# The top-ten attention layer as one straight program: sixteen heads on 128 queries per group, keys of three groups made first

**Profiler page.** One profiled execution on the slowest core, in us unless ns is written; L12 is line 12 of the kernel. 1 busy time (PEld: TensorE's weight loads), 2 busy tenths in 40 slices (PEclk: granted clock), 3 DMA queues, 4 the chain that ended last, 5 costly groups with the idle time before them and its releaser, 6 DMA issues. The chain is left out here.

```text
span 1509.5 us, 32870 instructions
## 1 busy us (share of the span) xinstructions
PE 1284.1 (85%) x13030; PEld 1034.2 (69%) x13030; DVE 690.9 (46%) x1458; ACT 627.5 (42%) x1554; POOL 428.9 (28%) x569
## 2 busy tenths in 40 slices
PE   3899999973699999991666649999999999968997
PEld 1566666652599999980444437888888888755665
DVE  3576777774130000003665335554546454235666
ACT  1444545420355445530222206554645555425442
POOL 5223335165000000003333264342433433142200
PEclk9999999985799999995777769999999999989999
DMA  9900000012599999976000000000000000000000
GB/s 348 399 2 2 2 2 2 2 57 76 196 345 325 330 323 335 321 251 219 22 28 28 1 1 1 2 1 2 2 1 1 2 2 1 1 0 2 16 16 30
DMA packets 83313, 139.49 MB, mean 92 GB/s; under 512 B 5344, under 2 KB 63712, under 8 KB 83040
## 3 DMA queue, kind: packets, MB, share of 16 engines
q1 hardware_dynamic: 78816, 128.07, 24.2%
q0 software_dynamic: 3072, 8.39, 1.6%
q10 hardware_dynamic: 1280, 1.01, 0.2%
HBM read 108.36 MB, written 29.10 MB: 91 GB/s over the span
## 5 line engine op out<-in xcount | busy, mean ns | idle before, releaser
L1344 ACT ACTIVATE w_ca<-scores,fc1b 128x128 f32<-128x128 f32 x312 | 113.9, 367 | 138.9 <-PE scores L1300 118.9
L873 ACT ACTIVATE reg<-scores 128x1024 f32<-128x1024 f32 x96 | 93.0, 1021 | 144.2 <-PE scores L663 143.9
L1300 PEld LDWEIGHTS scores<-reg 128*128 128x128 f32 x1248 | 147.6, 194 | 4.6 <-issue 2.6
L1300 PE MATMUL scores<-reg 128*128 128x128 f32 x1248 | 148.0, 278 | 2.1 <-issue 1.1
L943 DVE TENSOR_REDUCE reg<-scores 128x8 f32<-128x1024 f32 x96 | 113.0, 1219 | 63.2 <-PE scores L653 63.1
L1310 PE MATMUL bank<-reg,w_ca 128*128 128x256 f32 x624 | 141.1, 379 | 0.3 <-DVE small L1358 0.3
L1797 ACT ACTIVATE reg<-reg,mx 128x128 f32<-128x128 f32 x256 | 99.2, 389 | 83.1 <-DVE mx L1977 82.8
L1886 POOL TENSOR_TENSOR reg<-reg,rden 128x512 f32<-128x512 f32 x64 | 66.7, 1042 | 211.4 <-DVE rden L1982 211.4
L1367 DVE TENSOR_TENSOR reg<-bank,reg 128x256 f32<-128x256 f32 x39 | 16.6, 424 | 239.4 <-PE bank L1310 227.1
L1310 PEld LDWEIGHTS bank<-reg,w_ca 128*128 128x128 f32 x624 | 115.6, 190 | 14.5 <-DVE small L1358 0.3
L1713 PE MATMUL scores<-reg 128*128 128x128 f32 x1024 | 122.4, 279 | 0.5 <-ACT reg L1820 0.5
(11 more groups left out here) (251 smaller groups left out, 2345.0 us busy)
## 6 DMA issues: line engine op xcount, KB each, us to landing
reg<-in_fc SPq DMA_DIRECT2D x78, 1024.0 KB, 7.5
expert_rows<-reg SPq DMA_DIRECT2D x36, 480.0 KB, 14.7
reg<-expert_rows SPq DMA_DIRECT2D x39, 128.0 KB, 6.0
expert_rows<-reg SPq DMA_DIRECT2D x39, 128.0 KB, 6.8
xres<-in_x SPq DMA_DIRECT2D x1, 2048.0 KB, 11.7
ctxr<-in_ctx SPq DMA_DIRECT2D x1, 2048.0 KB, 8.5
w_l<-in_w_l SPq DMA_DIRECT2D x2, 1024.0 KB, 12.1
out<-xres SPq DMA_DIRECT2D x8, 256.0 KB, 2.2
```

The costliest lines, as they stand in the source:

```text
L873: ins = nc.scalar.activation(PT2[:, t % 2, 2 * half:2 * half + 2, :, :, :].rearrange("p r s c q -> p (r s c q)"), scores4[:, 2 * half:2 * ...
L1300: ins = nc.tensor.matmul(S[n % 4][:, 0:P], up_w8[j % 2][:, c, f * P:(f + 1) * P], xbT[:, j % 2, c, :], start=(c == 0), stop=(c == C - 1))
L1344: nc.scalar.activation(h1[:, j % 2, f, :], S[n % 4][:, 0:P], ACT.Gelu, bias=fc1b[:, bass.ds(e * FC + f, 1)]).then_inc(M["fc1_free"], 1)
```

**Timings so far.**

| what | before |
|---|---|
| time, median of three | 1512.86 us |
| profiled execution, its own time | 1511.3 us |
| span of the profiled execution | 1509.5 us |
| mean granted clock of TensorE | 0.92 of full speed |
| PE busy | 1284.1 us (85%) |
| DVE busy | 690.9 us (46%) |
| ACT busy | 627.5 us (42%) |
| POOL busy | 428.9 us (28%) |

**Reference program.**

```python
def _L1_xattn_ref(base_hidden, scaffold_hidden, in_proj_w, in_proj_b, out_w, out_b, score_w, score_b):
    scores = jnp.einsum('bnd,d->bn', base_hidden, score_w[0]) + score_b[0]
    _, topk_idx = jax.lax.top_k(scores, TOPK)
    sparse_hidden = jnp.take_along_axis(base_hidden, topk_idx[:, :, None], axis=1)
    ...
    q = (sparse_hidden @ Wq.T + bq).reshape(B, TOPK, H, dh).transpose(0, 2, 1, 3)
    k = (scaffold_hidden @ Wk.T + bk).reshape(B, -1, H, dh).transpose(0, 2, 1, 3)
    v = (scaffold_hidden @ Wv.T + bv).reshape(B, -1, H, dh).transpose(0, 2, 1, 3)
    logits = jnp.einsum('bhqd,bhkd->bhqk', q, k) * scale
    attn = jax.nn.softmax(logits, axis=-1)
    o = jnp.einsum('bhqk,bhkd->bhqd', attn, v).transpose(0, 2, 1, 3).reshape(B, TOPK, D)
    attn_out = o @ out_w.T + out_b
    return base_hidden.at[jnp.arange(B)[:, None], topk_idx].set(attn_out)
```

**Change tried.** The block ahead of the loop, the loop and the last body become one block with no barrier inside. The keys and values of groups 0 to 2 are made at its start; those of group 3 are made between the work of the other groups. Keys and queries are written by ACT in two copies by head parity, as the attention of the first layer has them. Scores are made once for the maxima (`scores`) and once more with the keys on partitions (`scores_turned`), after the maxima were subtracted in the queries' spare rows; the exponential is taken on the turned scores, and division comes after the products. The rows are gathered with one semaphore for each batch, two groups ahead. POOL no longer copies the context or the rows, nor scales probabilities; its gains for the third layer follow its gathers at once.

```diff
-        with nc.Fori(0, G - 1) as g:
-            best_tokens(g, False)
-        best_tokens(G - 1, True)
+            @block.gpsimd
+            def _(pool):
+                for g in range(G):
+                    if g >= 2:
+                        pool.wait_ge(M["taken"], 2 * GB * (g - 1))
+                    for j in range(GB):
+                        for k in range(2):
+                            nc.gpsimd.indirect_dma_start(picked[:, g % 2, j, k, :], None, ys_dram,
+                                                         bass.IndirectOffsetOnAxis(pick_row[:, k, g * GB + j:g * GB + j + 1], 0))\
+                                .then_inc(ld_pick[g * GB + j], 16)
+                pool.wait_ge(ld["l2"], 16 * 6)
+                for w, gain in ((wq2, "ln1"), (wkv2, "ln1"), (wg2, "ln2"), (wu2, "ln2")):
+                    for c in range(C):
+                        nc.gpsimd.tensor_scalar(w[:, c, :], w[:, c, :], col(gain, c), None, ALU.mult)
...
+                def scores(g):
...
+                    for s in range(2):
+                        for c in range(C):
+                            for j in range(GB):
+                                for r in range(4):
+                                    ins = nc.tensor.matmul(S[r][mine(j), (2 * s + c) * P:(2 * s + c + 1) * P],
+                                                           tok_Q[tok_rows(r), g % 2, s, c, mine(j)],
+                                                           tok_K[tok_rows(r), g % 3, s, c, keys_of(j)], start=True, stop=True)
+                    ins.then_inc(M["s_full"], 1)
...
+                def scores_turned(g):
+                    pe.wait_ge(M["sub_ok"], g + 1)
+                    for s in range(2):
+                        for c in range(C):
+                            for j in range(GB):
+                                for r in range(4):
+                                    a0 = (2 * s + c) * P + j * R
+                                    ins = nc.tensor.matmul(S[r][:, a0:a0 + R], tok_K[tok_rows(r), g % 3, s, c, keys_of(j)],
+                                                           tok_Q[tok_rows(r), g % 2, s, c, mine(j)], start=True, stop=True)
+                    ins.then_inc(M["st_full"], 1)
...
+                for g in range(2):
+                    turn_ctx(0, g)
+                    turn_ctx(1, g)
+                    keys(0, g)
+                    keys(1, g)
+                    values(0, g)
+                    values(1, g)
+                score_rows(0)
+                turn_ctx(0, 2)
+                turn_ctx(1, 2)
+                chosen_rows(0)
+                keys(0, 2)
+                keys(1, 2)
+                queries(0)
+                values(0, 2)
+                values(1, 2)
+                scores(0)
+                for g in range(G):
+                    if g > 0:
+                        put_back(g - 1)
+                    maxima_turned(g)
+                    if g + 1 < G:
+                        score_rows(g + 1)
+                    scores_turned(g)
+                    if g + 1 < G:
+                        chosen_rows(g + 1)
+                    if g == 1:
+                        turn_ctx(0, 3)
+                        turn_ctx(1, 3)
+                    if g == 2:
+                        values(0, 3)
+                        values(1, 3)
+                    products(g)
+                    if g + 1 < G:
+                        queries(g + 1)
+                    if g == 1:
+                        keys(0, 3)
+                        keys(1, 3)
+                    rows_out(g)
+                    if g + 1 < G:
+                        scores(g + 1)
+                put_back(G - 1)
...
+                nc.vector.memset(tok_max, 0.0)
+                nc.vector.memset(tok_V[:, :, :, :, :], 0.0).then_inc(M["pad_ok"], 1)
...
+                take(0)
+                scored(0)
+                choose(0)
+                take(1)
+                scored(1)
+                for g in range(G):
+                    maxima(g)
+                    if g > 0:
+                        replace(g - 1)
+                    subtract(g)
+                    if g + 1 < G:
+                        choose(g + 1)
+                    if g + 2 < G:
+                        take(g + 2)
+                    divide(g)
+                    if g + 2 < G:
+                        scored(g + 2)
+                    out_rows(g)
+                replace(G - 1)
```

More of the change, by code:

```diff
@@ L206, in build @@
         stored = sem("stored")
-        ld_picked = sem("ld_picked")
+        ld_pick = [sem(f"ld_pick{b}") for b in range(B)]
         up_in = [sem("up_in0"), sem("up_in1")]
@@ L221, in build @@
                  "stats_mid", "rstd_mid", "mid_ok",
-                 "row_stats", "rows_ok", "chosen_ok", "rows_at", "totals", "tables"]
+                 "row_stats", "rows_ok", "chosen_ok", "rows_at", "totals", "tables", "put_full"]
         M = {n: sem(n) for n in names}
@@ L1371, in build @@
         end_turn()
[L1374 to L1447, removed]
@@ L1449, in build @@
-        J_choose = Jobs(["row"])
+        tok_K = view(0, [3, 2, C, NT])
+        tok_V = view(6144, [3, GB, H, 2 * DH])
+        tok_P = view(12288, [4, 2, C, P])
+        picked = view(14336, [2, GB, 2, D])
+        tok_cT = view(18432, [C, NT])
+        colb = view(19456, [GB, P])
+        chosen_T = view(19968, [2, 3 * P])
+        gat = view(20736, [GB, R])
+        yo = view(20864, [D])
+        tok_oT = view(21120, [C, P])
+        tok_rd = view(21376, [C * P])
+        tok_max = view(21632, [C * P])
@@ new lines, in build @@
+        score, scoreb, n_above, n_tied, place, keep = [view(21888 + B * k, [B]) for k in range(6)]
+        w_ca_flat = w_ca[:, :, :].rearrange("p c n -> p (c n)")
+        tok_Q = w_ca_flat[:, 0:1024].rearrange("p (k s c n) -> p k s c n", k=2, s=2, c=C)
+        junk = w_ca_flat[:, 1024:2048].rearrange("p (k n) -> p k n", k=8)
+        tok_bias = out_bias[:, 0, :]
+        tok_bv = tok_rd
+        KV = ["hc0", "hc1", "k0", "k1", "v0", "v1"]
+        in_turn = [("bias", 0)] + [(n, g) for g in (0, 1) for n in KV]
@@ new lines, in build @@
+        in_turn += [("row", 0), ("hc0", 2), ("hc1", 2), ("xg", 0), ("k0", 2), ("k1", 2), ("q", 0), ("v0", 2), ("v1", 2)]
+        for g in range(G):
+            if g + 1 < G:
+                in_turn += [("row", g + 1), ("xg", g + 1)]
+            in_turn += {1: [("hc0", 3), ("hc1", 3)], 2: [("v0", 3), ("v1", 3)]}.get(g, [])
+            if g + 1 < G:
+                in_turn += [("q", g + 1)]
+            in_turn += {1: [("k0", 3), ("k1", 3)]}.get(g, [])
+            in_turn += [("y", g)]
+        tok_at = {n: (k % 2, k // 2) for k, n in enumerate(in_turn)}
@@ new lines, in build, with tok_claim, tok_done, tok_moved @@
+        assert len(tok_at) == len(in_turn)
+        tok_bank = [banks[5], banks[7]]
+        tok_full, tok_free = [M["b_full"], M["c_full"]], [M["b_free"], M["c_free"]]
+        def tok_claim(pe, n):
+            h, k = tok_at[n]
+            if k > 0:
+                pe.wait_ge(tok_free[h], k)
+            return tok_bank[h]
+        def tok_done(n):
+            return tok_full[tok_at[n][0]]
+        def tok_moved(n):
+            return tok_free[tok_at[n][0]]
+        def tok_await(eng, n):
+            h, k = tok_at[n]
+            eng.wait_ge(tok_full[h], k + 1)
+            return tok_bank[h]
@@ L1450, in build, with tok_await_moved, tok_rows, mine @@
+        def tok_await_moved(eng, n):
+            h, k = tok_at[n]
+            eng.wait_ge(tok_free[h], k + 1)
+        def tok_rows(r):
+            return slice(32 * r, 32 * r + 32)
+        def mine(j):
+            return slice(j * R, (j + 1) * R)
+        def keys_of(j):
+            return slice(j * P, (j + 1) * P)
         with nc.Block(no_gpsimd_drain=True) as block:
@@ L1452, in _ @@
             def _(sp):
+                for b in range(GB):
+                    sp.wait_ge(ld_pick[b], 32)
                 sp.dma_start(mask2, A["mask"].rearrange("b q k -> q b k")).then_inc(ld["mask"], 16)
@@ new lines, in _, with ctx_copy, keys, values @@
+            @block.scalar
+            def _(act):
+                def ctx_copy(c, g):
+                    bank = tok_await(act, (f"hc{c}", g))
+                    if g > 0:
+                        tok_await(act, ("v1", g - 1))
+                    nc.scalar.activation(tok_cT[:, c, :], bank[:, :], ACT.Copy).then_inc(tok_moved((f"hc{c}", g)), 1)
+                def keys(m, g):
+                    bank = tok_await(act, (f"k{m}", g))
+                    if g == 3:
+                        act.wait_ge(M["st_full"], 1)
+                    for s in range(2):
+                        ins = nc.scalar.activation(tok_K[:, g % 3, s, m, :], bank[:, :], ACT.Identity,
+                                                   scale=head_scale[:, s:s + 1], bias=qk_bias[:, 1, s, m:m + 1])
+                    ins.then_inc(tok_moved((f"k{m}", g)), 1)
+                def values(v, g):
```

(162 more changed lines are left out.)

216 lines of the change are left out of this document (97 added, 119 removed).

**Outcome.** Faster: a run takes 2.8% less time than it did.

The changed kernel takes 1469.1 us (median of four, 1468.16 to 1469.91), the kernel before 1512.47 us beside it. The ratio is 0.9715, with a 95% interval of 0.9699 to 0.9732: 43 us less.

A forecast was written before the change was run, and what follows sets the result against it. No engine was the bound, but a chain of groups kept apart by barriers. Scores from 726 us, 96 us for four groups, 5 and 4 more end the layer near 832 instead of 885: 53 us less, 1460 us (1438 to 1484).

The forecast's parts named there:

- No engine is the bound; groups are a chain, with an idle block ahead: Layer before the change: engines pass one group round, barriers stop the next; 41.4 us a body, 30 us ahead nearly without PE.
- 726 was forecast: Start of group 0's scores in the changed layer, 44 us in, after three groups' preparation, bias, first choice and queries.
- 11 us a group for preparation: First block of the changed layer: PE's turning, keys and values, estimated at 11 us for each of three groups.
- POOL's gains run until 884 us and end the layer late: Last body before the change: POOL's gains run until 884.1 us; in the changed kernel they run early and hidden.
- 24 us a group: Changed layer's chain from scores to output rows and hand-overs, without a barrier: 24 us a group, 96 us for four.
- 5 us for group 3's keys and values: Changed layer, after the first block: keys and values of group 3 add 5 us to the four groups' 96 us.
- 4 for the last rows: End of the changed layer: the last rows add 4 us.
- first and turned scores: Within each group's chain: scores of 128 instructions at 37 ns, 4.7 us, and the turned scores the same.
- the quarter-width matmuls would lose their overlap: Scores with 32-column operands: 146 instead of 37 ns for 256 instructions, 28 us a group, about 1573 us; slower: chance 0.03.

**Why the prediction was right, and where its sum was off.**

**The main cause.** The forecast was 1460 us, between 1438 and 1484, and the kernel went from 1512.5 to 1469.1 us, a gain of 43 us instead of 53. The gain comes mainly from the schedule, not from cheaper attention. Undone one on top of the other, three moves cost: the overlap between groups, with each group's keys, values and queries made only after the rows of the group before were put back, 13.6 us (1469.1 to 1482.7); holding group 0's preparation back until its tokens were chosen, 12.5 us (to 1495.1); holding POOL's 20 us of weight gains back to the end, 8.4 us (to 1503.6). That is 34.5 of the 43.5 us. The medians carry some 2 to 4 us of scatter each. Measured inside the layer, from its first DVE instruction to the next layer's, the first costs 13.6 us too, and the second 10.9: it delays the first scores by 8.1, and the rest is a later stretch that ran at a lower clock. The weight gains cost 11.7 us when put back alone into the changed kernel and gave 11.4 when moved ahead alone in the kernel before, but inside the layer 8.6 and 10.2 us; so the runs do not show that their price depends on what surrounds them.

The 9.0 us left to the kernel before (1512.6 beside that last run) arise ahead of the first scores, which come 38.4 us into the layer with all three moves undone and 47.4 us in the kernel before. The gathered rows are added as each batch arrives, so group 0's tokens are chosen at 703.4 us and not at 710.2, and the barrier's 1.9 us behind that are gone. Behind the first scores the two kernels take 153.8 and 154.7 us: the new attention form, the missing barriers there and POOL's missing copies come out even, together.

**"No engine is the bound; groups are a chain, with an idle block ahead" held for the kernel before.** In the old first 30 us PE was busy 1.12 us; now it is busy 35.25 of the first 47 us, and the first scores start at 727.0 us, where 726 was forecast and 730.3 was the time before. Only part of that was free: with only group 0 prepared ahead of them the first scores came 14 us sooner in the layer. The forecast of 11 us a group for preparation was close (group 1's took 9.5 us, from 701.2 to 710.7 us). Without the overlap between groups the time from scores to scores went back from 28.4 to 39.0 us in the mean, near the 41.7 us of the kernel before. In the changed kernel itself PE is near to being the bound: it is busy 26.25 of 29.88 us and 25.98 of 31.74 us in the second and third period.

**"POOL's gains run until 884 us and end the layer late" held**, at 8 to 12 us by the three runs that price it.

**"24 us a group" and "5 us for group 3's keys and values" are the terms that were mis-sized, mainly because they took PE's full clock for granted.** The forecast had 105 us from the first scores to the end (96 for four groups, 5 for group 3's keys and values, 4 for the last rows). It was 117.5 us. The three periods took 85.1 us where 77 were forecast (three times 24, and 5). The last group took 28.7 us to its last row where 28 were forecast (24 and 4). And 3.7 us without work on any engine, between the last row and the next layer, were not in the sum.

Most of the terms came from the first layer's attention, where the granted clock is 1.00. In this layer the mean is 0.66 to 0.71, and 0.50, the 1.2 GHz level, in the turned scores of groups 1 to 3. In the last group PE was busy 3.05 of the 7.7 us before its turned scores, since it waited for the maxima and the subtraction, and then the clock stood at 0.50 through turned scores of 7.05 us, where 4.7 were forecast. Picking the chosen rows (3.62 us, where group 0's took 1.94) and group 3's values (6.22 us, where the other groups' took 3.7) ran low too, and both lie ahead of the products in PE's order. Group 3's turning, keys and values were 11.9 us of PE's time in all where 5 were forecast, and 11.0 even with PE's waits filled, so that term was too small at either clock. With matmuls of no use in PE's waits the clock stood at 1.00 in the turned scores of groups 1 to 3, which took 3.77 us, every period was 23.5 to 24.2 us, with group 3's keys and values in two of them, and the kernel took 1452.3 us. So the clock costs at least 16.8 us. That kernel still ran its first period at 0.78 and the two others at 0.93, so what the full clock would give throughout was not measured.

The Trainium skill, "TensorE: Matmul & The Clock Gate", section "HAM oscillation — how this bites in real kernels", tells of a matmul kernel in which bursts of work alternate with longer waits for DMA: the clock is throttled in each wait, every burst starts at the low clock anew, and the advice is to restructure the loop so that TensorE stays warm. The trace here agrees in kind, though the waits were for DVE and 2.5 and 2.2 us long in the last group: 0.50 through the turned scores behind them, 1.00 once they were filled.

**Two errors in that sum nearly cancelled, which is luck.** At the measured clock first and turned scores took 9.0 us together, where 9.4 were forecast; that the last group came within 1 us of its forecast rests on this. With the waits filled the same group took 22.5 us, not 28, so at a high clock the sum was too long. The first scores of a group were put at 4.7 us, by the first layer's 32 instructions in 1.17 us. They took 1.9 us: 128 instructions with 32x32 weights, 15 ns each. The turned scores have 32x128 weights and took 29 ns each at the full clock (3.77 us by 128) and 55 ns at half. The pace goes with the columns of the weights more than with the moving columns: the first layer's products, with 128 columns in both, took 37 ns each. Whether it is the load of the weights that sets it, or how many such products fit on the array side by side, no run separates. The Trainium skill, "TensorE: Matmul & The Clock Gate", section "LDWEIGHTS (loading the stationary operand)", says that the number of columns sets a load's time and not the rows contracted. The trace agrees in kind: a load of 32x128 has a mean of 189 ns in the first layer's attention, one of 128x128 194 ns in the experts, one of 32x32 a median of 102 ns.

**The rival, that the quarter-width matmuls would lose their overlap (1573 us), did not happen**: it asked for 146 ns an instruction, and even at half clock they took 55.

**What the forecast did not say is that the new attention form is a longer chain.** From the start of its scores to its last row the last group takes 28.7 us, before it was 18.9. Part of that is the group before, whose rows are put back in between: with all three moves undone nothing stands in between, and it takes 24.7 us (837.2 to 861.9). With the waits filled it is 22.5 us (797.6 to 820.1). The longer chain is made up for by what went with it, the missing barriers and POOL's missing copies, and by the other groups' work that runs beside it. That the old form under the new schedule would be faster still is an inference; it wasn't run.

**What to carry to other kernels.**

Look for the stretch in which the main engine does nothing (here 1.1 us of work in 30) and ask what later work has its inputs ready by then; moving it there shortens every later turn of the chain. Look also at which engine arrives last at each barrier: one block of POOL work behind its urgent work, and not ahead of it, cost 8 to 12 us. Wait for each piece of a gather by itself: the additions of the gathered rows began at 690.6 us and not at 698.5, though no run changed this alone. And when durations are borrowed from another stage, compare the granted clock of both stages first: this stage ran the same instructions at 0.50 that cost half as much at 1.00.

**What was not expected of the hardware.**

PE shown as busy 7.03 of 7.03 us had a granted clock of 0.50 all that time; only its waits ahead of it differ from the filled kernel, where 3.70 of 3.70 us ran at 1.00. Once low, the clock stayed low through long gap-free work: in group 2 PE was shown as busy from 789.65 to 800.2 us without a pause, at 0.50 all that time. So a busy share says nothing of the clock here, and matmuls without any use bought 16.8 us.

While POOL multiplied the gains (728.6 to 748.7 us), DVE's eight additions of gathered rows took 6.50 us. With POOL's gains held back to the end, and nothing else changed, the same additions took 4.12:

```profile
738.43 6.50 DVE L1733 SCALAR_TENSOR_TENSOR xres<-reg,pick_gate,xres 128x256 f32<-128x256 f32 x8
```

```profile
740.49 4.12 DVE L1734 SCALAR_TENSOR_TENSOR xres<-reg,pick_gate,xres 128x256 f32<-128x256 f32 x8
```

It cost nothing here: DVE was done with them at 744.9 us, and the sums it needed next came from PE at 746.9.
